# Expert rows rounded up to 128 instead of 256 in a sorted mixture-of-experts kernel

### Which function is being tuned?

```python
def _L0_ffn_ref(x, gate_w, w1, w2, w3):
    flat = x.reshape(-1, d)                              # 4096 tokens of 128
    probs = jax.nn.softmax(flat @ gate_w.T, axis=-1)     # 8 experts
    weights, idx = jax.lax.top_k(probs, TOPK)            # the best 2
    weights = weights / jnp.sum(weights, axis=-1, keepdims=True)
    combine = jnp.sum(jax.nn.one_hot(idx, E) * weights[..., None], axis=1)
    h1 = jnp.einsum('nd,ehd->neh', flat, w1)             # 256 hidden
    h3 = jnp.einsum('nd,ehd->neh', flat, w3)
    y = jnp.einsum('neh,edh->ned', jax.nn.silu(h1) * h3, w2)
    return jnp.einsum('ned,ne->nd', y, combine)
x = x + 0.5 * _L0_ffn_ref(_layernorm(x), ...)
x = x + _L0_attn_ref(_layernorm(x), WQ, WK, WV, WO)
x = x + 0.5 * _L0_ffn_ref(_layernorm(x), ...)
```

### What does the change do?

Rows of an expert are rounded up to 128. A unit still has 256 rows, but its halves may belong to two experts, so both halves have registers of their own, and each up product of 128x256 becomes two of 128x128. `NH` is the number of halves (31, 39, 39, 27), `NT` that of units: 16, 20, 20, 14. Dense units stay as they are. Registers are still read four at a time. The unit numbers that pace scatters and gathers are set anew. Allocations that only change their size are left out of the diff.

```diff
 D0 = (12, 26)
 DT = (4, 6)
 BLOCKS = tuple(n // 2 for n in DT)
-NT = tuple((2 * n * P + E * (SLOTS - 1)) // SLOTS for n in RT)
-NTMAX = max(NT)
+NH = tuple((2 * n * P + E * (P - 1)) // P for n in RT)
+NT = tuple((n + 1) // 2 for n in NH)
+NHMAX = 2 * max(NT)
 RTMAX = max(RT)
-ETILES = RTMAX * P // SLOTS
 
 Y_TILE = tuple(sum(NT[:s]) for s in range(SETS))
 Y_SECOND = Y_TILE[SECOND]
...
                    [(s, t, k) for s in (2, 3) for t in range(RT[s]) for k in range(2)])
 
         def gather_unit(p, d):
-            return U_TILE[3] + 2 + 9 * d // 13 if p else U_TILE[1] + 2 + 7 * d // 10
+            return U_TILE[3] + 1 + 13 * d // 20 if p else U_TILE[1] + 1 + 3 * d // 5
 
         assert gather_unit(0, 2 * EARLY - 1) + 2 * LAG < U_SECOND
         assert gather_unit(0, len(GATHERS[0]) - 1) < U_SECOND
...
             def first_pace(n):
 
                 if n >= FREE:
-                    pool.wait_ge(hi_done, done((n - FREE) * 7 // 10, D_H))
+                    pool.wait_ge(hi_done, done((n - FREE) * 13 // 20, D_H))
                 elif n >= 4 and n % 2 == 0:
                     pool.wait_ge(rg_ready, min(GROUPS, 3 + n // 2))
 
...
                 n = RT[s]
                 dve.wait_ge(m0_ready, done(M0_SUMS[s]))
                 total = bank[:, B_M0, n * E:(n + 1) * E]
-                link(v_.tensor_tensor(over[:, :, :], total.unsqueeze(2).broadcast_to([P, E, ETILES]),
+                link(v_.tensor_tensor(over[:, :, :], total.unsqueeze(2).broadcast_to([P, E, RTMAX]),
                                       bounds[:, :, :], ALU.is_gt))
                 link(v_.tensor_reduce(ntiles[:, :], over[:, :, :], AX.X, ALU.add))
                 link(v_.tensor_tensor(shares[:, :, :], ntiles[:, :].unsqueeze(1).broadcast_to([P, E, E]),
...
                 link(v_.tensor_reduce(start[:, :], shares[:, :, :], AX.X, ALU.add))
 
                 v_.scalar_tensor_tensor(place[:, 0:n, :],
-                                        start[:, :].unsqueeze(1).broadcast_to([P, n, E]), float(SLOTS),
+                                        start[:, :].unsqueeze(1).broadcast_to([P, n, E]), float(P),
                                         bank[:, B_M0, 0:n * E].rearrange("p (a b) -> p a b", b=E),
                                         ALU.mult, ALU.add).then_inc(m0_freed, 1)
 
...
 
             def tile_experts(s):
 
-                n = NT[s]
+                n = 2 * NT[s]
                 link(v_.tensor_tensor(passed[:, 0:n, :], tile_no[:, 0:n, :],
                                       start[:, 1:E].unsqueeze(1).broadcast_to([P, n, E - 1]),
                                       ALU.is_ge))
...
             column_regs = [pe.alloc_register(f"weight_column{k}") for k in range(COLUMNS)]
             columns = [[] for _ in range(SETS)]
 
-            def weight_columns(s, count=None):
+            def weight_columns(s, count):
 
                 i0 = len(columns[s])
-                i1 = min(NT[s], i0 + (count or NT[s]))
+                i1 = min(2 * NT[s], i0 + count)
                 if i0 == i1:
                     return
-                base = Y_TILE[s] - (Y_SECOND if s >= SECOND else 0)
+                base = 2 * (Y_TILE[s] - (Y_SECOND if s >= SECOND else 0))
                 regs = [column_regs[(base + i) % COLUMNS] for i in range(i0, i1)]
                 pe.wait_ge(tiles_done, s + 1)
                 pe.load(regs, woffset[0:1, s, i0:i1])
...
                                                 (h3_ready, prod_done, B_H3, w3h, w3l)):
                     pe.wait_ge(read, freed(n))
                     for c in range(2):
-                        cols = bass.ds(columns[s][i] + c * P, P)
-                        last = split_product(bank[:, b0 + n % 2, c * SLOTS:(c + 1) * SLOTS],
-                                             wh[:, cols], wl[:, cols], x[:, 0], x[:, 1])
+                        for h in range(2):
+                            cols, rows = bass.ds(columns[s][2 * i + h] + c * P, P), slice(h * P, (h + 1) * P)
+                            c0 = c * SLOTS + h * P
+                            last = split_product(bank[:, b0 + n % 2, c0:c0 + P], wh[:, cols], wl[:, cols],
+                                                 x[:, 0, rows], x[:, 1, rows])
                     last.then_inc(ready, 1)
                     if between is not None and ready is h1_ready:
                         between()
 
-            def down(n, offset):
+            def down(n, offsets):
                 q = n % D_HID
                 toks = [[slice(c * SLOTS + u * P, c * SLOTS + (u + 1) * P) for c in range(2)] for u in range(2)]
                 dst = [y_half(n)[:, u * D:(u + 1) * D] for u in range(2)]
                 pe.wait_ge(hi_done, done(n, D_H))
                 for u in range(2):
                     for c in range(2):
-                        cols = bass.ds(offset + c * D, D)
+                        cols = bass.ds(offsets[u] + c * D, D)
                         t_.matmul(dst[u], hidh[:, q, toks[u][c]], w2h[:, cols], start=u + c == 0, stop=False,
                                   skip_group_check=True)
                         t_.matmul(dst[u], hidh[:, q, toks[u][c]], w2l[:, cols], start=False, stop=False,
...
                 pe.wait_ge(lo_done, done(n, D_H))
                 for u in range(2):
                     for c in range(2):
-                        cols = bass.ds(offset + c * D, D)
+                        cols = bass.ds(offsets[u] + c * D, D)
                         last = t_.matmul(dst[u], hidl[:, q, toks[u][c]], w2h[:, cols], start=False, stop=c == 1,
                                          skip_group_check=True)
                 last.then_inc(y_ready, 1)
...
                 if s == 0 and i < 2:
                     pe.wait_ge(y_weighted, 2 * (Y_DENSE[1] - 1 + i))
                 pe.wait_ge(y_copied, freed(Y_TILE[s] + i))
-                down(U_TILE[s] + i, columns[s][i])
+                down(U_TILE[s] + i, columns[s][2 * i:2 * i + 2])
 
             def dense_down(p, m, e):
                 n = E * m + e
...
                     pe.wait_ge(y_weighted, 2 * (Y_DENSE[p] + n - 1))
                 elif p == 1:
                     pe.wait_ge(y_copied, done(sum(NT) - 2 + n, D_Y))
-                down(U_DENSE[p] + n, e * HID)
+                down(U_DENSE[p] + n, [e * HID, e * HID])
 
             def experts(s, beside=None):
                 for i in range(NT[s]):
...
                             for use in (max_use(b) + 1, max_use(b) + 2):
                                 pe.wait_ge(m1_freed, use)
                                 no_use(pe, use, m1_ready)
-                    if b == ROUTED + 2:
+                    if b in (ROUTED + 2, ROUTED + 3):
                         weight_columns(2, PIECE)
 
             def second_columns(slot):
-                if slot >= NT[0] - 8:
+                if slot >= NT[0] - 7:
                     weight_columns(1, PIECE)
 
             def first_groups(slot):
```

More of the change, by code:

```diff
@@ L140, in build_macaron @@
         value_row = sb("value_row", [P, 2 * D // 32, 32], F32)
-        bounds = sb("bounds", [P, E, ETILES], F32)
+        bounds = sb("bounds", [P, E, RTMAX], F32)
         before = sb("before", [P, E, E], F32)
-        tile_no = sb("tile_no", [P, NTMAX, E - 1], F32)
+        tile_no = sb("tile_no", [P, NHMAX, E - 1], F32)
         stats = sb("stats", [P, TILES, 6], F32)
@@ L169, in build_macaron @@
         chosen = sb("chosen", [P, RTMAX + 1, E], BF16)
-        over = sb("over", [P, E, ETILES], F32)
+        over = sb("over", [P, E, RTMAX], F32)
         ntiles = sb("ntiles", [P, E], F32)
@@ L173, in build_macaron @@
         start = sb("start", [P, E], F32)
-        passed = sb("passed", [P, NTMAX, E - 1], F32)
-        expert = sb("expert", [P, NTMAX], F32)
-        woffset = sb("woffset", [P, SETS, NTMAX + 1], I32)
+        passed = sb("passed", [P, NHMAX, E - 1], F32)
+        expert = sb("expert", [P, NHMAX], F32)
+        woffset = sb("woffset", [P, SETS, NHMAX + 1], I32)
         place = sb("place", [P, RTMAX, E], F32)
@@ L603, in routing_constants @@
                 ps.memset(before[:, :, :], 1.0).then_inc(consts, 1)
-                ps.iota(bounds[:, :, :], pattern=[[0, E], [SLOTS, ETILES]], base=0, channel_multiplier=0,
+                ps.iota(bounds[:, :, :], pattern=[[0, E], [P, RTMAX]], base=0, channel_multiplier=0,
                         allow_small_or_imprecise_dtypes=True).then_inc(consts, 1)
-                ps.iota(tile_no[:, :, :], pattern=[[1, NTMAX], [0, E - 1]], base=0, channel_multiplier=0,
+                ps.iota(tile_no[:, :, :], pattern=[[1, NHMAX], [0, E - 1]], base=0, channel_multiplier=0,
                         allow_small_or_imprecise_dtypes=True).then_inc(consts, 1)
```

### Where does the old version spend its time?

One profiled execution on the slowest core, in us unless ns is written; L12 is line 12 of the kernel. 1 busy time (PEld: TensorE's weight loads), 2 busy tenths in 40 slices (PEclk: granted clock), 3 DMA queues, 4 the chain that ended last, 5 costly groups with the idle time before them and its releaser, 6 DMA issues.

```text
span 645.4 us, 21068 instructions
## 1 busy us (share of the span) xinstructions
PE 501.6 (78%) x7950; PEld 392.8 (61%) x7950; DVE 460.3 (71%) x1089; ACT 382.6 (59%) x723; POOL 269.6 (42%) x322
## 2 busy tenths in 40 slices
PE   1328778889878577887878886778678899999894
PEld 1327657678767345555655664555457679877773
DVE  5646765456576877898989899766348466578787
ACT  5956545556455255666666675555566457567674
POOL 7464345650655032333332100345523550566662
PEclk9999898999899868999999999898999999999998
DMA  9970943447753321374522120210024356743231
GB/s 276 326 253 34 281 84 83 131 112 124 163 129 101 119 64 30 105 227 118 148 63 72 31 76 12 81 60 32 31 62 112 111 133 132 157 108 95 67 83 53
DMA packets 124992, 72.29 MB, mean 112 GB/s; under 512 B 51936, under 2 KB 118752, under 8 KB 124896
## 3 DMA queue, kind: packets, MB, share of 16 engines
q1 hardware_dynamic: 117984, 56.78, 33.5%
q0 software_dynamic: 6912, 14.17, 8.1%
HBM read 18.88 MB, written 34.87 MB: 83 GB/s over the span
## 4 chain that ended last, share of the span: by engine, by line
PE 26%; DVE 24%; issue 6%; ACT 3%; another core or an unknown queue 1%; DMA 1%; POOL 0%; DVEq 0%; ACTq 0%; POOLq 0%
DVE negmax L1310 9%; PE bank L1520 4%; PE bank L1518 4%; PE bank L1519 3%; DVE pt L1185 3%; PE bank L1761 2%; DVE X L1202 2%; PE bank L1659 2%; PE bank L1651 2%; PE bank L1653 1%; ACT pt L941 1%; PE bank L1791 1%; PE bank L1838 1%; PE bank L1823 1%
## 5 line engine op out<-in xcount | busy, mean ns | idle before, releaser
L691 POOL DMA_INDIRECT yg<-sorted_y,row x108 | 110.5, 1023 | 139.5 <-PE bank L1659 56.3
L941 ACT ACTIVATE pt<-bank 128x768 f32<-128x768 f32 x128 | 103.8, 811 | 90.1 <-PE bank L1800 85.1
L1193 DVE SCALAR_TENSOR_TENSOR pt<-bank,pt 128x512 f32<-128x512 f32 x122 | 84.3, 691 | 101.9 <-ACT pt L823 42.9
L677 POOL DMA_INDIRECT sorted_x<-xs,row x108 | 112.3, 1040 | 101.0 <-ACT pt L829 36.9
L1310 DVE TENSOR_REDUCE negmax<-bank 128x6 f32<-128x768 f32 x128 | 121.4, 952 | 27.9 <-PE bank L1778 24.4
L823 ACT ACTIVATE pt<-bank 128x512 f32<-128x512 f32 x122 | 72.9, 598 | 35.1 <-PE bank L1520 28.4
L1185 DVE TENSOR_TENSOR pt<-pt 128x512 f16<-128x512 f32 x122 | 83.2, 682 | 0.3 <-ACT pt L829 0.3
L1651 PE MATMUL bank<-w2h,pt 128*128 (+1 forms) x488 | 74.3, 223 | 10.3 <-ACT pt L829 6.0
L1761 PE MATMUL bank<-zc 63*64 63x128 f16 (+1 forms) x1024 | 48.3, 266 | 41.5 <-DVE negmax L1310 34.2
L829 ACT ACTIVATE pt<-pt 128x512 f16<-128x512 f32 x122 | 76.9, 630 | 2.3 <-DVE pt L1193 1.5
L1653 PE MATMUL bank<-w2l,pt 128*128 (+1 forms) x488 | 73.1, 223 | 2.2 <-issue 2.0
(11 more groups left out here) (181 smaller groups left out, 1308.5 us busy)
## 6 DMA issues: line engine op xcount, KB each, us to landing
sorted_y<-yb SPq DMA_DIRECT2D x82, 128.0 KB
zc<-qk_rows SPq DMA_DIRECT2D x96, 64.0 KB
sorted_x<-zeros SPq DMA_DIRECT2D x2, 2944.0 KB, 14.0
qk_rows<-qksplit SPq DMA_DIRECT2D x8, 512.0 KB
sorted_x<-zeros SPq DMA_DIRECT2D x1, 2432.0 KB, 11.6
sorted_x<-zeros SPq DMA_DIRECT2D x1, 2176.0 KB, 10.3
X<-x_in SPq DMA_DIRECT2D x8, 256.0 KB, 5.2
zc<-w_up SPq DMA_DIRECT2D x8, 256.0 KB, 6.4
```

The lines of the kernel that those rows point to most:

```text
L677: ps.indirect_dma_start(out=sorted_x[s], out_offset=bass.IndirectOffsetOnAxis(ap=row[:, s, k, t:t + 1], axis=0), in_=xs[:, R0[s] + t, :], ...
L691: ps.indirect_dma_start(out=yg[:, a % D_YG, k, :], out_offset=None, in_=sorted_y[s], in_offset=bass.IndirectOffsetOnAxis(ap=row[:, s, k, t ...
L941: s_.activation(pt[:, hg, (u % 2) * 768:(u % 2 + 1) * 768].rearrange("p (a n) -> p a n", a=2), bank[:, B_ST:B_ST + 2, 0:384], ACT.Exp, sca ...
L1193: v_.scalar_tensor_tensor(prod[:, n % D_H], bank[:, B_H3 + n % 2, :], 1.0 / WSCALE, silu[:, n % D_H], ALU.mult, ALU.mult).then_inc(prod_do ...
```

### How long did it take before?

| | us |
|---|---|
| time, median of 3 runs | 655.29 (649.11 to 657.64) |
| the profiled execution | 647.17, span 645.4 |
| PE, PEld busy | 501.6, 392.8 |
| DVE, ACT, POOL busy | 460.3, 382.6, 269.6 |
| 100 to 144 us (routed units): PE busy | 37.47 of 44.00, granted clock 0.99 |
| 570 to 646 us (the end): PE, DVE busy | 61.36, 59.22 of 76.00, granted clock 0.96 |
| zero fill of the first `sorted_x`, 2432.0 KB | 11.6 |

### Faster or slower?

The kernel now needs 5.5% more time.

The changed kernel takes 689.79 us (median of 10 runs, 688.52 to 692.07) against 653.92 us for the kernel before on the same chip: ratio 1.055, 95% interval 1.051 to 1.059. It is 36 us slower, and the forecast of 642 us, with 630 to 655 as its range, missed it.

What follows compares the result with a forecast made beforehand. The prediction took TensorE to set the pace in the routed stretches. Its sum, 655.3 - 23.8 - 1.8 + 2 + 9 + 3 = about 644 us, was taken as 642 because some routing waits shrink; range 630 to 655.

Steps and rivals of the forecast that it cites:

- They need about twelve more address calculations a unit: 1 to 3 us in all.: Routed units on TensorE: finer up products and about twelve more address calculations a unit add 1 to 3 us in all.
- Its rival, that the calculations aren't hidden and the kernel takes about 666 us: Calculations and readings cost each of 70 units 0.5 us, 35 us in place of 11; no chance of its own.
- 12 x 1.98 = 23.8 us, on the path.: Routed stretches: twelve units fewer, six in each pass, at 1.98 us of TensorE's time each, save 23.8 us.
- the prediction had put 1 us there: Dense end of the kernel: one more addition costs 1 us.
- where 1.8 had been put: First set's zero fill: shrinks from 19 to 16 units, saving 1.8 us of its 11.6.
- So I expect little from the finer products.: Units' up products, 24 of 128 columns for twelve of 256: little cost, 1 to 3 us with the address calculations.
- 13 x 0.7 = 9 us: Register readings of four: nine more in the unit stretches and four more in attention, 0.7 us each, add 9 us.
- the 8.1 us that the prediction divided by its readings: First pass before the change: TensorE's "issue" idle time in three rows, over 11 readings, taken as 0.7 us each.

### Why was the prediction wrong?

**The main cause.** The changed kernel is 36 us slower because the change doubles the address calculations on TensorE's queue, from 12 to 24 in each unit, since each half of a unit has a register of its own; the calculations, and with them the register readings, now set the pace in place of the products. With the same 70 units and 24 up products a unit, but constant addresses and neither calculations nor readings, the kernel, measured twice, took the time of before (644.86 and 646.25 us, 1.000 and 0.999), so the two together cost the whole 36 us; the 8 us that twelve units fewer brought and the 6 to 8 us that the finer products took cancel. A calculation takes 0.113 us of the queue (eight down products, each with one, stand 0.114 us apart; the first eight calculations of a unit's up products take 117.09 - 116.19 = 0.90 us). 24 x 0.113 us and four products without one at 0.057 us are 2.94 us; the measured unit takes 3.0 to 3.2 us, where its products alone take 1.98. Twelve calculations, 1.58 us by the same sum, were hidden under the products: with twelve an undisturbed unit without a reading takes 2.0 us again. The second routed stretch of the changed kernel is 33 such units and seven gaps of 1.2 us at readings, 107 to 114 us by this, and measured 111.2. With both halves addressed by one register, and 24 products, 70 units and all readings kept, the kernel took 651.75 us, 1.007 of before, against 1.055 for the change: twelve calculations a unit are worth 4.8 points, about 31 us, with readings that are as slow as the changed kernel's.

**"They need about twelve more address calculations a unit: 1 to 3 us in all."** This is the step that failed. The number of calculations was right, the price wrong: 1.0 to 1.2 us for a unit in place of 0.01 to 0.04 us. The prediction looked at how fast pairs of weight load and matmul can follow each other, 0.03 us in rows without a calculation, and gave the calculations next to no price of their own. The trace of before held the answer: alike down products were 0.11 us apart with a new address and 0.055 without. Its rival, that the calculations aren't hidden and the kernel takes about 666 us, had the right mechanism: its 35 us for calculations and readings is what the two cost in the kernel, though an undisturbed unit grew by twice the 0.5 us it put. Its 666 us was too low because it kept the 24 us for the fewer units.

The Trainium skill, "TensorE: Matmul & The Clock Gate", section "Wait — 56ns, not 53.3ns?", gives 55.6 ns for matmuls of 128 columns back to back at the 2.4 GHz level of the clock, and a floor of about 25 ns however small they are. The traces agree with 0.055 us and 0.03 us, but only for products with no address to calculate; those with one took twice as long.

**"12 x 1.98 = 23.8 us, on the path."** This failed too. With twelve units fewer, whole products, constant addresses and no readings the kernel took 641.33 us, 0.988 of before (0.980 to 0.995): 8 us. A unit of 1.98 us is one that nothing disturbs; on average a unit took 114.3 / 41 = 2.8 us in the first pass of before, and the difference doesn't shrink with the units. ScalarE waited about 21 us there under "remote" and for stores before it could copy a result, before and with twelve units fewer. The end, the same 24 dense units with the gathers and additions beside them, took 3.6 to 6.3 us more in every traced kernel with fewer units; the prediction had put 1 us there. The first set's zero fill became 1.3 us shorter, 10.3 in place of 11.6 us, where 1.8 had been put; yet the stretch up to the first copy of a result grew by 7.2 us in the changed kernel.

**"So I expect little from the finer products."** Right in kind, too low in size. With everything else alike, 24 products of 128 columns took 1.007 of the kernel before and twelve of 256 took 0.998 with one register for a unit; with constant addresses and no readings it was 0.999 and 0.988. That is 6 to 8 us, where the prediction had 1 to 3 with the calculations included.

**"13 x 0.7 = 9 us" for the register readings.** Near in size, wrong in reason. Idle time under "issue" isn't the readings' own: in the kernel with constant addresses and no reading, three rows from 60 to 195 us have 13.8 us of it, more than the 8.1 us that the prediction divided by its readings. The readings did cost more, but less by their number than by their length: four registers took 0.33 us in most readings of before and 1.00 us in the changed kernel's second, third and fourth set, with gaps of 1.2 us in the products. With moves of constants in place of the readings the changed kernel took 675.3 us, 1.040 of before against 1.055: 10 to 14 us. Writing each reading twice told nothing, as the second one was never executed.

The Trainium skill, "Runtime: NRT & Kernel Launch", section "Instruction fetch mechanics", gives some 200 ns for each register that a load fetches from memory; four would be an estimated 0.8 us by that figure. The traces have 0.33 and 1.00 us for four, from SBUF.

**Why 36 us and not more.** About 1.1 us for each of 70 units would be 77 us, and 17 gaps of 1.2 us at readings 20 more. The slower units hid waits that the faster ones have: over the whole kernel, ScalarE's copies of results waited 20.8 us under "remote" and 17.4 us for stores in the kernel with the same units but neither calculations nor readings, and 3.4 and 1.6 us in the changed one. That these waits stand in for the difference is read from the traces; no run took them away by themselves.

**What stays open.** What causes the stretches in which TensorE starts a product only every 0.7 us, under "issue", as the first gathers of a pass begin; and why the start and the end are some microseconds longer in every kernel with the new unit numbers. The old pacing with fewer units wasn't tried. And why a reading of four registers takes 1.00 us in three of the four sets: the longer row of the table, in which the fours of these sets no longer begin at a multiple of four entries, fits them, though not the first readings of a kernel, which take about 1 us from any row; a kernel with a row of 44 entries, which would test it, wasn't run.

### What carries over to other kernels?

Finer granularity with addresses in registers is paid on the engine's queue: count register operations for each matmul, price one by the distance of two alike matmuls with and without it, and compare the sum of a unit with the sum of its products. Before a number of units is multiplied by their undisturbed time, the average time of a unit over the stretch should be set beside it: what lies between the two doesn't go away with the units. An instruction that is written twice, or whose result nothing uses, must be counted in the trace before its run is read as a price: here neither was executed. Replacing it by another did give a price. And a table whose rows change length can change what reading it costs, so the length of one reading belongs into the comparison too.

### What did the runs show of the hardware that was not expected?

- A register operation that the profile shows with 32 to 51 ns delayed TensorE's next product to 0.113 us after the last one, where 0.055 us is the distance without it.
- A reading of four registers from SBUF took 0.33 us in most cases in the kernel before and, from 84 us on, in the first set of the changed one, and 1.00 us in the changed one's other sets, with a gap of 1.2 us in the products. Such a reading opened a gap with half the calculations too: with one register for both halves, units with a reading took 3.0 to 3.6 us and undisturbed ones without 2.0.
- In the kernel with constant addresses and no readings, TensorE started some products only every 0.7 us, with nothing that the profile shows to wait for, for 10 us from 163 us on, just after the first gathers had begun at 160 us. The kernel before has shorter stretches of the same kind. From the timeline of PE of the kernel without readings:

```profile
170.06 0.27 PE L1518 MATMUL bank<-pt,w1h 128*128 128x128 f16 x1 [0.40 <-issue]
170.76 0.29 PE L1519 MATMUL bank<-pt,w1h 128*128 128x128 f16 x1 [0.44 <-issue]
171.47 0.28 PE L1520 MATMUL bank<-pt,w1l 128*128 128x128 f16 x1 [0.42 <-issue]
```
